# Attention after the Fourier layers: one loop over image pairs in place of staged loops with norms between them

**Profile.** The page is one execution under the profiler, slowest core; times in us unless marked ns, Lnnn a source line. Parts: engine busy times, 40 slices in busy tenths (PEclk is TensorE's granted clock), DMA queues, the critical chain, the costliest instruction groups (busy, mean ns, idle before and its releaser), DMA issues.

```text
span 1370.1 us, 35599 instructions
## 1 busy us (share of the span) xinstructions
PE 1040.1 (76%) x14403; PEld 687.5 (50%) x14403; DVE 842.0 (61%) x1378; ACT 729.1 (53%) x1403; POOL 373.6 (27%) x380
## 2 busy tenths in 40 slices
PE   4199799699799699798898565039947308999996
PEld 3066589666588566687665121026634203333332
DVE  2078899778899688898688344961144694122221
ACT  2066678766588666688666332012224216766663
POOL 3031062420163310444210210360006700223322
PEclk9599999999899999899999778557868658999998
DMA  7900021200211100213001200400000000523331
GB/s 165 53 7 2 2 97 36 75 2 2 86 30 41 54 3 2 95 25 87 3 3 30 51 0 37 184 0 0 0 0 1 0 0 1 94 64 73 88 74 28
DMA packets 44183, 54.71 MB, mean 40 GB/s; under 512 B 20912, under 2 KB 30096, under 8 KB 43536
## 3 DMA queue, kind: packets, MB, share of 16 engines
q1 hardware_dynamic: 37744, 45.52, 13.6%
q0 software_dynamic: 3392, 4.41, 2.6%
q10 hardware_dynamic: 2912, 2.81, 0.7%
HBM read 44.09 MB, written 1.82 MB: 34 GB/s over the span
## 4 chain that ended last, share of the span: by engine, by line
PE 39%; DVE 25%; issue 21%; POOL 7%; ACT 4%; SPq 2%; DMA 1%; POOLq 0%; DVEq 0%; ACTq 0%
PE ps L774 7%; PE ps L784 5%; DVE S L1352 4%; DVE v L1347 4%; DVE phase L1352 4%; PE ps L761 4%; PE ps L749 4%; PE ps L728 3%; PE ps L653 3%; PE ps L894 3%; PE ps L897 2%; DVE v L1570 2%; POOL v L566 2%; DVE st L1410 2%; PE ps L882 2%
## 5 line engine op out<-in xcount | busy, mean ns | idle before, releaser
L1410 DVE BATCH_NORM_STATS2 st<-v 128x6 f32<-128x512 f32 x256 | 163.2, 682 | 38.4 <-ACT v L1161 38.1
L1161 ACT ACTIVATE v<-ps,sm 128x512 f32<-128x512 f32 x192 | 116.1, 687 | 70.0 <-PE ps L784 69.9
L1304 ACT ACTIVATE v<-ps,XB 128x512 f32<-128x512 f32 x192 | 116.1, 689 | 69.0 <-PE ps L971 69.0
L653 PE MATMUL ps<-ident,v 128*128 128x128 f32 x768 | 126.4, 292 | 19.2 <-DVE v L1347 19.2
L1670 DVE SCALAR_TENSOR_TENSOR v<-ps,Yr,v 128x512 f32<-128x512 f32 x48 | 36.0, 751 | 166.7 <-PE ps L1002 140.6
L774 PE MATMUL ps<-v,lps 64*64 64x512 f32 (+1 forms) x1024 | 124.6, 601 | 1.9 <-ACT v L1161 1.9
L465 POOL COPY XB<-phase 128x512 f32<-128x512 f32 (+1 forms) x64 | 53.2, 865 | 214.2 <-PE ps L749 161.8
L784 PEld LDWEIGHTS ps<-iy,S 64*128 64x128 f16 x3072 | 85.9, 94 | 49.8 <-DVE S L1380 49.5
L971 PE MATMUL ps<-v 128*128 (+1 forms) x432 | 104.5, 383 | 0.5 <-DVE v L1616 0.5
L784 PE MATMUL ps<-iy,S 64*128 64x128 f16 x3072 | 96.9, 216 | 0.5
L653 PEld LDWEIGHTS ps<-ident,v 128*128 128x128 f32 x768 | 85.6, 146 | 22.5 <-DVE v L1347 22.3
(11 more groups left out here) (259 smaller groups left out, 2464.5 us busy)
## 6 DMA issues: line engine op xcount, KB each, us to landing
v<-masks SPq DMA_DIRECT2D x24, 512.0 KB, 8.1
phase<-in_fw SPq DMA_DIRECT2D x21, 384.0 KB, 4.3
W<-in_fw SPq DMA_DIRECT2D x16, 384.0 KB, 6.3
v<-norms SPq DMA_DIRECT2D x2, 3072.0 KB, 12.5
phase<-in_fw ACTq DMA_DIRECT2D x6, 384.0 KB, 4.9
Xr<-Yr SPq DMA_DIRECT2D x48, 36.0 KB, 2.2
Xr<-Yr POOLq DMA_DIRECT2D x48, 36.0 KB, 2.1
W<-in_w SPq DMA_DIRECT2D x2, 576.0 KB, 7.4
```

The costliest lines, as they stand in the source:

```text
L653: mm = pe.transpose(ps[:, TP[n % 4], 128 * j:128 * j + 128], src, ident[:, :])
L1161: act.activation(v[:, o:o + 512], ps[:, OP[c % 4], :], ACT.Identity, bias=bw if l > 0 else wb).then_inc(oe_done, 1)
L1304: act.activation(hid[:, e, 512 * fh:512 * fh + 512], ps[:, m % 4, :], ACT.Gelu, bias=B1[:, m:m + 1], scale=1.0 / WS).then_inc(gelu_done, 1)
L1410: dve.bn_stats(st[:, (g * 8 + c) * 6:(g * 8 + c) * 6 + 6], v[:, o:o + 512]).then_inc(bs_done, 1)
```

**Old kernel.**

| what | value |
|---|---|
| median of 3 runs | 1369.28 us (1364.49 to 1375.95) |
| profiled execution: its own time, its span | 1371.9 us, 1370.1 us |
| busy, share of the span | PE 76%, DVE 61%, ACT 53%, POOL 27% |
| mean granted TensorE clock | 0.877 |
| loop of x: first ScalarE copy to last copy of sums | 796.5 to 844.4 us |
| recurrence, norm of values, scans, multiply by r | 844.4 to 912.1 us |
| loop of scores and values, norm of a | 912.2 to 1026.4 us |
| loop of y and e (ends with the last TensorE product) | 1026.6 to 1081.2 us |
| norm of v, sum, norm of h, halves, turns, routing | 1081.7 to 1138.1 us |
| feed-forward | 1138 to 1370 us |

**Task.**

```python
def step(carry, v_prev):                       # over the 192 tokens, all images at once
    x_state, rho = carry
    x_update = relu(v_prev @ Dx.T)
    x_t = 0.97 * x_state + x_update
    x_t = x_t / maximum(sum(abs(x_t), axis=-1, keepdims=True), 1e-12)
    a_star = einsum('bdn,bn->bd', rho, x_t)
    y_core = _ln(a_star) @ Dy.T
    y_t = relu(y_core) * relu(x_t)
    v_star = _ln(y_t @ E.T)
    rho_t = 0.97 * rho + _ln(v_prev)[:, :, None] * x_t[:, None, :]
    return (x_t, rho_t), v_star
h = h + _attn(_layernorm(h))
h = h + _ffn(_layernorm(h))                    # _ln, _layernorm: (x - mean) / sqrt(var + 1e-5)
```

**Patch.**

`PARTS` are the first 4 pairs and the other 12; the sums, the recurrence and the row c of each part go on their own. The sum over the states is written four times 96 wide at partitions 0, 32, 64 and 96, scaled by XS, and VectorE takes half of the relus. x is no longer multiplied by r: VectorE scans one pair at a time, r is turned by TensorE into a factor of each token (`rT`), and goes into the values (`vsc`) and into a (`a_scaled`). E is centred once, so that v has no mean; the norm of a is carried as a factor (`qq`) to v. Square sums, roots and factors, the sum with h and its norm are made in five `PIECES` of the pairs, inside the loop or behind it. The five engines have one unrolled loop over m, in which pair m is scored while pair m - 1 goes through y and pair m - 2 through e. GpSimd splits W1 in six parts in the loop. Nine of the twelve turns of h lie ahead of the feed-forward, the last three and the routing in its first steps, the exponential behind its third gelu, and the turns of the mask in its last step instead of its ninth.

```diff
+XS, AS = 2.0 ** -5, 2.0 ** 3
+PARTS = (0, 4), (4, NJ)
+PIECES = (0, 4), (4, 8), (8, 12), (12, 14), (14, 16)
...
+        Ur = v[:, 0:96 * NJ].rearrange("p (j i) -> p j i", i=96)
...
+        rT, vsc, qq, qv = (Xr[:, 4400 + NT * i:4400 + NT * (i + 1)] for i in range(4))
...
+            for h, (j0, j1) in enumerate(PARTS):
+                row0, n, span = rows[h].start, j1 - j0, slice(2 * j0 * T, 2 * j1 * T)
+                sp.wait_ge(ur_done, j1)
+                for c in range(4):
+                    sp.dma_start(Yr[row0 + c // 2:row0 + 2 * n:2, 896 + 96 * (c % 2):992 + 96 * (c % 2)],
+                                 Ur[32 * c:32 * c + 1, j0:j1].rearrange("p j i -> p (j i)")).then_inc(u_moved[h], 16)
+                sp.wait_ge(chained, h + 1)
+                sp.dma_start(rdram[0, span].rearrange("(b t) -> b t", t=T), csum[h]).then_inc(c_out, 16)
+                sp.wait_ge(c_out, 16 * (h + 1))
+                sp.dma_start(cB[:, span], rdram[0:1, span].partition_broadcast(128)).then_inc(c_in, 16)
...
+            def values(j):
+                pool.wait_ge(vsc_done, part_of(j) + 1)
+                if j >= 2:
+                    pool.wait_ge(a_done, j - 1)
+                pool.tensor_tensor(Vs[:, j % 2], eb[:, 3 * j:3 * j + 3], vsc[:, 3 * j:3 * j + 3].unsqueeze(2).broadcast_to([128, 3, D]),
+                                   ALU.mult).then_inc(vs_done, 1)
                 pool.wait_ge(vs_done, j + 1)
...
+            for j in range(NJ):
+                token_low(j, es_done, el_done)
             pool.wait_ge(w1_in, 32)
+            values(0)
+            for m in range(NJ + 1):
+                if m + 1 < NJ:
+                    values(m + 1)
+                if m < NJ:
+                    token_low(m, as_done, al_done)
+                if m >= 1:
+                    y_low(m - 1)
+                if 3 <= m < 9:
+                    w1_part(m - 3)
...
-            pairs(turn_e, u_mm, u_sum)
...
+                    for c in range(4):
+                        o = j * 384 + 96 * c
+                        mm = pe.matmul(ps[32 * c:32 * c + 32, 6 + j % 2, 0:96], ones, xa[:, nh, o:o + 96], start=nh == 0, stop=nh == 1)
...
+            def turn_r(h):
+
+                pe.wait_ge(chained, h + 1)
+                n, r = PARTS[h][1] - PARTS[h][0], rows[h]
+                o = ps[:, 4, 0:3 * n].rearrange("p (j t) -> p j t", t=3)
                 for two in range(2):
-                    o = two * T
+                    pe.matmul(o[64 * two:64 * two + 64, :, 0], rsum[h][:, 0:SX], ident[r, r.start + two:r.stop:2], start=True, stop=True)
+                pe.matmul(o[:, :, 1:3], rsum[h][:, SX:T], ident[r, r].rearrange("p (j b) -> p j b", b=2),
+                          start=True, stop=True).then_inc(r_turns, 1)
...
-            pairs(scores, values)
...
-            in_turns(pe, NJ // 2, (turn_a, 1), (y_mm, 2), (e_mm, 3))
...
+            for n in range(NJ + 2):
+                if n < NJ:
+                    turn_e(n)
+                if 1 <= n <= NJ:
+                    u_mm(n - 1)
+                if n >= 2:
+                    u_sum(n - 2)
+            turn_r(0)
+            for m in range(NJ + 2):
+                if m < NJ:
+                    scores(m)
+                if 1 <= m <= NJ:
+                    turn_a(m - 1)
+                if m < NJ:
+                    values(m)
+                if 1 <= m <= NJ:
+                    y_mm(m - 1)
+                if m >= 2:
+                    e_mm(m - 2)
+                if m == 1:
+                    turn_r(1)
+                if 11 <= m < 17:
+                    turn_h(m - 11)
+            for k in range(6, 9):
+                turn_h(k)
...
+                if k == 0:
+                    for n in range(9, NC):
+                        turn_h(n)
+                if k == 1:
+                    pe.wait_ge(e2T_late, 3)
+                    for n in range(NC):
+                        route(n)
...
-                if k == 8:
-                    pe.wait_ge(steps, STEP_M)
+                if k == NSH - 1:
+                    pe.wait_ge(mk_done, 1)
...
+            for m in range(NJ + 6):
+                for p in ending(m, 1):
+                    root(cols(p), va_in, p + 1, va_root)
+                for p in ending(m, 3):
+                    root(cols(p), vw_in, p + 1, vw_root)
+                for p in ending(m, 5):
+                    root(cols(p), vh_in, p + 1, vh_root)
+                if m < NJ:
+                    act.wait_ge(av_done, m + 1)
+                    token_copy(m, tr2_done, as_done)
+                if 1 <= m <= NJ:
+                    y_high(m - 1)
+                if 2 <= m < NJ + 2:
+                    v_copy(m - 2)
+                for p in ending(m, 0):
+                    if p >= 1:
+                        act.wait_ge(va_in, p)
+                    square(sqA, eb, p, sqa_done)
+                for p in ending(m, 2):
+                    if p >= 1:
+                        act.wait_ge(vw_in, p)
+                    act.wait_ge(ve_done, PIECES[p][1])
+                    square(sqW, vb, p, sqw_done)
+                for p in ending(m, 4):
+                    act.wait_ge(hc_done, p + 1)
+                    square(sqH, eb, p, sqh_done)
+                for p in ending(m, 5):
+                    act.wait_ge(hn_done, p + 1)
+                    act.activation(ehl[:, cols(p), 0], eb[:, cols(p)], ACT.Copy).then_inc(hh_done, 1)
+                if 11 <= m < 17:
+                    h_turned(m - 11)
+                if m == 17:
+                    for k in range(6, 9):
+                        h_turned(k)
...
-            norm(vb, eb, tmp, 2)
-            assert done[0] == STEP_V
-            dve.wait_ge(c_in, 16)
-            for nh in range(2):
-                do(dve.tensor_tensor_scan(xa[:, nh], cB, xa[:, nh], 0.0, ALU.mult, ALU.add))
-            dve.wait_ge(r_in, 16)
-            do(dve.tensor_tensor(xa[:, 1], xa[:, 1], rB, ALU.mult))
...
+            for n in range(NJ + 1):
+                if n == 9:
+                    chain(0)
+                if n < NJ:
+                    e_turned(n)
+                if n >= 1:
+                    u_relu(n - 1)
+                if n == 0:
+                    do(dve.tensor_tensor(rv2, rst, rst, ALU.mult))
+                    do(dve.tensor_tensor(nt, rv2, vs, ALU.mult))
+                    signal(dve.tensor_scalar(ve, nt, 1.0 / D, EPS, ALU.mult, ALU.add), ve2_in, 1)
+                if n == 3:
+                    dve.wait_ge(ve2_root, 1)
+                    rsqrt(everything)
+                    do(dve.tensor_copy(vsc, rst))
...
+            def r_turned(h):
+                j0, j1 = PARTS[h]
+                c = slice(3 * j0, 3 * j1)
+                dve.wait_ge(r_turns, h + 1)
+                do(dve.tensor_scalar(rT[:, c], ps[:, 4, 0:3 * (j1 - j0)], 1.0 / XS, None, ALU.mult))
+                signal(dve.tensor_tensor(vsc[:, c], vsc[:, c], rT[:, c], ALU.mult), vsc_done, h + 1)
+
+            def scan(j):
+                c = slice(j * 384, j * 384 + 384)
+                dve.wait_ge(c_in, 16 * (part_of(j) + 1))
+                for nh in range(2):
+                    dve.tensor_tensor_scan(xa[:, nh, c], cB[:, c], xa[:, nh, c], 0.0, ALU.mult, ALU.add).then_inc(scanned, 1)
+
+            def decay(j):
+                s = j % 2
+                if j >= 2:
+                    dve.wait_ge(a_done, j - 1)
+                dve.wait_ge(si_done, j + 1)
+                dve.tensor_tensor(Ai[:, s], ps[:, 0, 0:T], Di, ALU.mult).then_inc(ai_done, 1)
+                dve.wait_ge(sx_done, j + 1)
+                dve.tensor_tensor(At[:, s].rearrange("p (b t) -> p b t", b=2),
+                                  ps[:, 1, 0:256].rearrange("p (b t) -> p b t", b=2),
+                                  Dt.unsqueeze(1).broadcast_to([128, 2, TXT]), ALU.mult).then_inc(ax_done, 1)
+
+            def a_scaled(j):
+                dve.wait_ge(a_done, j + 1)
+                c, blocks = slice(3 * j, 3 * j + 3), ps[:, 2:4, :].rearrange("p k (h n) -> p (k h) n", h=2)[:, 0:3, 0:D]
+                dve.scalar_tensor_tensor(eb[:, c], blocks, AS, wide(rT[:, c]),
+                                         ALU.mult, ALU.mult).then_inc(av_done, 1)
...
+            def summed(p, squares, done_sem):
+                c = cols(p)
+                dve.wait_ge(done_sem, p + 1)
+                do(dve.tensor_reduce(vs[:, c], squares[:, 0:c.stop - c.start], AX.X, ALU.add))
+
+            def a_stats(p):
+                c = cols(p)
+                summed(p, sqA, sqa_done)
+                signal(dve.tensor_scalar(ve[:, c], vs[:, c], 1.0 / (D * AS * AS), EPS, ALU.mult, ALU.add), va_in, p + 1)
+
+            def a_factor(p):
+                c = cols(p)
+                dve.wait_ge(va_root, p + 1)
+                rsqrt(c)
+                do(dve.scalar_tensor_tensor(qq[:, c], rst[:, c], 1.0 / AS, rT[:, c], ALU.mult, ALU.mult))
+                do(dve.scalar_tensor_tensor(qv[:, c], qq[:, c], 1.0 / D, qq[:, c], ALU.mult, ALU.mult))
```

(178 more changed lines are left out.)

423 lines of the change are left out of this document (189 added, 234 removed).

**Predicted.** Each attention stage was taken to have its own limit: TensorE in scores and values, VectorE alone between the loops. Savings 68 + 16 + 42 + 10 = 136, less 4, 6 and 7, give 119 us: 1250 us, 8 in 10 between 1212 and 1285.

**After the run.** Change in run time: -9.3%.

| | before | changed |
|---|---|---|
| median | 1369.74 us (4 runs, 1364.49 to 1375.95) | 1242.68 us (4 runs, 1238.15 to 1244.67) |
| ratio | | 0.9066, 95% interval 0.9021 to 0.9112 |
| profiled span | 1370.1 us | 1241.0 us |
| mean granted TensorE clock | 0.877 | 0.918 |

127 us are gone, 9.3%.

A forecast was written before the change was run, and what follows sets the result against it.

The forecast's parts named there:

- The figure for the merged loop: Scores, values, y and e in one loop: 9.2 us a pair, 156 us, where the two loops took 152.
- The 68 us between the sums and the scores: From the last copy of the sums to the end of the row multiply, TensorE idle: 68 us off the path.
- 6 us for starting the merged loop: Cost added at the start of the merged loop by chain, row factors and first scans: 6 us.
- 16 us of norm between the loops: The norm between the two loops, 1010.5 to about 1027 us, comes off the path: 16 us.
- 42 of the 56 behind them: From last value row to logits, 56 us: 42 saved, 14 kept for the last norms and the turns.
- The x loop was to lose 10 us: Loop making x: about 10 of its 45 us saved by skewed stages and a relu shared by ScalarE and VectorE.
- Table loads, later routing and the later turns of the mask: Added cost of the exponential's table loads, later routing and later mask transposition: 7 us.
- 8.3 us a pair: TensorE's need in the merged loop: 6.1 us a pair for scores and values plus 2.2 for y and e.
- nearly 7 in lock step: VectorE's need per pair in the merged loop: 1.6 us scan, 2.6 decay, turns, scaling and gate, 2.6 norms.
- The norms in the loop, 2.6 us a pair: Norms in pieces inside the merged loop: 2.6 us a pair of VectorE's nearly 7, below TensorE's 8.3.
- The strongest way to slower: Merged loop: no pairs overlap, each pays about 18.5 us, 140 us more, 1390 us; slower by over 1% given 0.03.

**Why the prediction was right, and which of its steps were not.**

The forecast was 1250 us in a range of 1212 to 1285; the kernel takes 1242.7. The direction, the size and the main mechanism hold. The figure for the merged loop came out right in part by luck: TensorE's share of it was put too high, and the norms in it were taken as hidden, which they are not.

**The main cause.** The loops were separated by stretches in which TensorE did next to nothing, and the change puts that work next to TensorE's or removes it. In one variant of the changed kernel the scans and the recurrence (of the last twelve pairs) stood ahead of the scores again, the norms behind the loops, and the two loops were built in the order of before, with the operations as changed. It took 1308.8 us, 66 of the 127 us; 6 of them are waits of TensorE (seven of 0.87 us) of that variant alone, so some 60 us are owed to where the work stands. In the traces, 114 us (48.3 + 66.0) stand outside the loops in that variant and 19 (1.1 + 17.9) in the changed kernel, and for this the merged loop takes 152.8 us where the two loops take 126.1 (73.3 + 52.8). The same variant with scores and values in alternation took 1286.5 and 1302.2 us in the runs compared, 44 and 60 us over the changed kernel.

With the matmuls of scores and values of the first variant also put back image by image it took 1339.3 us, 30.5 more. What is left to the 1370 us of before, 31 us, no run put back. Between the last sum and the first gelu VectorE is busy 125.7 us in that last variant and 167.0 us in the kernel before, whose multiply by r alone takes 19.3; so removed operations are a large part of it. But 17 us are the norm of a, which stood between the loops before and in no variant, and 7 us are the shorter x loop, while other stretches are 14 us longer.

**Step by step.**
- The 68 us between the sums and the scores come off the path: right. The stretch from 844.4 to 913.2 us has become one of 1 us, as the recurrence of the first four pairs runs inside the x loop. I charged 6 us for starting the merged loop, and 1 is seen.
- So do 16 us of norm between the loops and 42 of the 56 behind them: they are gone from these places (from the last product of e to the first gelu it is 17.9 us and not 61.3, 43 less), but the merged loop pays them back, as the last two points say.
- The x loop was to lose 10 us: it lost 7. Its sums take TensorE 0.54 us a pair and not 1.37, since four parts go to four groups of partitions, but in most pairs TensorE now waits 0.73 us for GpSimd's low halves.
- Table loads, later routing and the later turns of the mask were to cost 7 us: from the first gelu on the kernel is 4 us longer.
- The merged loop was to take 9.2 us a pair, 156 us: it took 152.8. The steps under that figure failed. I gave TensorE 8.3 us a pair by adding its old stages, and VectorE nearly 7 in lock step behind it. TensorE was busy 7.0 us a pair and VectorE 7.5. With the norms alone moved behind the loop it took 111.6 us, 7.0 a pair with TensorE busy 5.9 at a higher granted clock (0.89 and not 0.76). So 8.3 was too much, mainly since I missed that the new code lets the products of two images run together: with these matmuls image by image in the changed kernel TensorE was busy 7.9 us a pair (126.6 of 158.6 us). This order alone is worth 30.5 us in the staged kernel (1308.8 to 1339.3 us), but 7 in the changed one (1242.7 to 1249.4 us), where VectorE's queue holds most of the loop.
- The norms in the loop, 2.6 us a pair, I counted below TensorE's 8.3. Their size was right, but they are not hidden there: taking them out shortened the loop by 41 us, as much as VectorE's work in it fell, and lengthened the tail by 39, and the kernel took 1238.3 us. Where they stand hardly matters; the 4 us between the two kernels lie inside their intervals.

The strongest way to slower, every pair paying its whole chain of some 18.5 us, did not come: pairs overlap, at 9.5 us each.

**Why single edits do not add up.** In the changed kernel, the norms behind the loop alone give -4 us, all scans and the recurrence ahead of it +21, and two loops in place of one +20; the three together give +74. About 21 of these are a poor second loop of that variant (75 us, 54 before the change; built as before it took 52). For the rest this reading is argued, not shown: a stage taken out of VectorE's queue shortens a loop while that queue holds it; with all three edits the loop of scores and values is TensorE's (busy 68.6 of 69.3 us), and the work outside it costs its full length.

What stays open: how the last 31 us part between removed operations and the place of the norm of a, as no run put either back. The share of the place, some 60 us, rests on one variant whose runs agree within 5 us; its near relative gave 44 and 60.

**What to carry to other kernels.**

Look first for stretches in which the engine that bounds the loops does nothing, here 68, 16 and 56 us; their work is worth moving when it can go pair by pair. Then add up the queue of every engine in the merged loop: once another one holds it, as VectorE does here, most of what is moved in comes back as a longer loop (41 us for 41 of norms, 19 for 30 of scans), and a faster TensorE is worth little (7 us where it is worth 30 in a loop that TensorE holds). Order small matmuls so that neighbours go to different halves of the output partitions.

**What the runs showed of the hardware.**

The granted clock does not follow TensorE's gaps alone. With the norms in the loop it was 0.76 over the merged loop, with TensorE idle 40 of 153 us; without them it was 0.89 with 17 of 112 us idle, and 1.00 from 880 to 940 us, with 7 of 60 idle. But the loop of scores and values of the kernel before, with TensorE busy 96.4 of 96.6 us, was granted 0.78, and the same loop of a staged variant, busy 71.3 of 72.0 us, 0.73. No run here shows what parts them. The 384-wide products of y began 0.32 us apart in one turn of the changed kernel (at 922 us, granted clock 0.50) and 0.16 in the next (at 929 us, granted clock 1.00), the step between the two levels of 1.2 and 2.4 GHz.

Small operations of VectorE can wait for GpSimd. In the changed kernel, VectorE:

```profile
932.62 1.31 DVE L1564 TENSOR_TENSOR Xr<-Xr 128x12 f32<-128x12 f32 x1
933.96 0.17 DVE L1565 TENSOR_TENSOR Xr<-Xr 128x12 f32<-128x12 f32 x1
```

and GpSimd at that time:

```profile
931.66 2.24 POOL L570 TENSOR_TENSOR v<-v 128x768 f16<-128x768 f32 x1 [0.86 <-ACT v L1302]
```

A product on 12 columns takes 0.17 us, and 1.31 where it began inside GpSimd's subtraction; it ends at 933.93 us, the other at 933.90. The nine products of this line on 12 columns took 6.3 us in all, 0.70 each. The Trainium skill, "SBUF — State Buffer", section "SBUF: two separate sides", calls the pair of ports that both engines share an exclusive lock, held for the whole instruction; a VectorE operation with two SBUF inputs contends for it with a GpSimd operation that reads SBUF. The trace agrees here: both inputs of the product are in SBUF, and it ended when GpSimd's subtraction did.
